# Second attention: bias add and row maximum in one VectorE operation a head, a job ahead; scores by row groups; division after the values

**Trace summary.** How to read it: one execution, slowest core, us unless ns; L and a number is a source line. 1 busy time by engine, 2 the same in 40 slices (tenths; PEclk the granted TensorE clock), 3 DMA queues, 4 the chain that set the end, 5 groups by cost and what they waited for, 6 DMA issues and landing times.

```text
span 2391.5 us, 81638 instructions
## 1 busy us (share of the span) xinstructions
PE 2271.0 (95%) x34944; PEld 1573.3 (66%) x34944; DVE 1760.3 (74%) x2707; ACT 1380.1 (58%) x2778; POOL 1595.7 (67%) x931
## 2 busy tenths in 40 slices
PE   7789999999999999999999999999987888889998
PEld 5456666666666666666666666666655666657776
DVE  3678888888888788878887888888846888853332
ACT  2256666666666666666666666666644666643442
POOL 1298888988898889888988888898833132201111
PEclk9799999999999999999999999999987999989999
DMA  4011112111221112211121112111121000000000
GB/s 116 3 38 36 32 34 67 44 34 31 60 53 33 32 36 60 52 32 36 44 59 40 36 32 61 49 37 32 33 77 48 1 1 2 1 1 1 5 5 9
DMA packets 77303, 83.91 MB, mean 35 GB/s; under 512 B 24964, under 2 KB 48786, under 8 KB 76946
## 3 DMA queue, kind: packets, MB, share of 16 engines
q1 hardware_dynamic: 76946, 78.70, 12.9%
HBM read 26.56 MB, written 1.07 MB: 12 GB/s over the span
## 4 chain that ended last, share of the span: by engine, by line
PE 63%; DVE 19%; issue 10%; ACT 5%; POOL 2%; SPq 0%; ACTq 0%; DMA 0%; POOLq 0%; DVEq 0%
PE bank L565 8%; PE bank L646 7%; PE bank L658 6%; DVE n L1288 5%; PE lnbank L586 4%; PE obank L635 4%; ACT qk L950 3%; PE bank L576 3%; PE obank L627 3%; PE sbank L602 3%; PE bank L666 3%; PE obank L612 3%; PE obank L868 2%; PE sbank L868 2%; PE sbank L791 2%
## 5 line engine op out<-in xcount | busy, mean ns | idle before, releaser
L1281 DVE TENSOR_TENSOR qk<-bank,tab 128x1024 f32<-128x1024 f32 x384 | 468.8, 1221 | 193.6 <-ACT qk L950 193.5
L1601 POOL TENSOR_TENSOR rn<-n2m,cst 128x16 f32<-128x16 f32 x192 | 562.5, 2930 | 16.0
L1597 POOL TENSOR_TENSOR qk<-qk 128x1024 f32<-128x1024 f32 x192 | 454.4, 2366 | 157.9 <-DVE qk L1281 157.9
L950 ACT ACTIVATE qk<-bank 128x512 f32<-128x512 f32 x384 | 226.9, 591 | 313.8 <-PE bank L565 313.8
L565 PE MATMUL bank<-wqk,xs 128*128 128x512 f32 x768 | 404.9, 609 | 1.4 <-ACT qT L968 0.7
L1605 POOL TENSOR_TENSOR qk<-qk,rn 128x1024 f32<-128x1024 f32 x192 | 365.1, 1902 | 28.2 <-POOL rn L1601 0.9
L576 PEld LDWEIGHTS bank<-cst,qk 128*128 128x128 f32 x1536 | 191.7, 141 | 215.1 <-issue 170.7
L576 PE MATMUL bank<-cst,qk 128*128 128x128 f32 x1536 | 232.3, 274 | 10.8 <-POOL qk L1605 10.7
L1288 DVE TENSOR_REDUCE n<-qk 128x16 f32<-128x1024 f32 x192 | 232.1, 1209 | 0.0
L1609 POOL TENSOR_TENSOR lnr<-lnv,cst 128x2 f32<-128x2 f32 (+1 forms) x76 | 54.2, 713 | 248.4 <-DVE lnv L1165 248.4
L586 PE MATMUL lnbank<-wv,xs 128*64 128x512 f32 x768 | 207.2, 618 | 0.0
(11 more groups left out here) (362 smaller groups left out, 4239.3 us busy)
## 6 DMA issues: line engine op xcount, KB each, us to landing
vp<-vp SPq DMA_DIRECT2D x672, 65.0 KB, 2.0
wqk<-in_L_ffn_Wqkv SPq DMA_DIRECT2D x24, 256.0 KB, 3.6
wv<-in_L_ffn_Wqkv SPq DMA_DIRECT2D x6, 512.0 KB, 4.2
wo<-in_L_ffn_Wo SPq DMA_DIRECT2D x6, 512.0 KB, 4.2
xs<-Z SPq DMA_DIRECT2D x48, 64.0 KB, 2.4
xs<-Z SPq DMA_DIRECT2D x48, 63.8 KB, 2.1
vp<-in_L_ffn_w SPq DMA_DIRECT2D x1, 2048.0 KB, 13.2
mw<-in_L_ffn_w SPq DMA_DIRECT2D x8, 256.0 KB, 6.8
```

The lines of the kernel that those rows point to most:

```text
L1281: tt(qk[:, both, :].rearrange("p o (h d) -> p o h d", d=DH), heads(bank[c % 2][:, :]).unsqueeze(1).broadcast_to([P, 2, PAIRS, DH]), table. ...
L1597: tt(direct, direct, swapped, ALU.add).then_inc(sum_done, 1)
L1601: tt(rn[:, m % 2, :], n2m[:, :], const("mhalf"), ALU.pow).then_inc(rn_done, 1)
```

**Timings so far.**

| what | value |
|---|---|
| time, median of 3 runs | 2390.89 us |
| time of the profiled execution | 2393.39 us |
| its span | 2391.5 us |
| busy share of the span: PE, DVE, ACT, POOL | 95%, 74%, 58%, 67% |
| mean granted TensorE clock | 0.973 |

**Reference program.**

```python
def _L1_attn_ref(x, Wq, Wk, Wv, Wo, rel_emb):
    B, S, D, H = (2, 256, 128, 16)
    HD = D // H
    ...
    q = q * cos + _rotate_half(q) * sin
    k = k * cos + _rotate_half(k) * sin
    ...
    bias = rel_emb[buckets].transpose(2, 0, 1)[None]
    scores = jnp.einsum('bhqd,bhkd->bhqk', q, k) / sqrt(HD) + bias
    causal = jnp.tril(jnp.ones((s, s), dtype=bool))
    scores = jnp.where(causal, scores, jnp.float32(-1000000000.0))
    attn = jax.nn.softmax(scores, axis=-1)
    ctx = jnp.einsum('bhqk,bhkd->bhqd', attn, v)
    ctx = ctx.transpose(0, 2, 1, 3).reshape(b, s, d)
    return ctx @ Wo
...
x = x + _layernorm(_L1_attn_ref(_layernorm(x, axis=-1), L1_attn_Wq, L1_attn_Wk, L1_attn_Wv, L1_attn_Wo, L1_attn_rel_emb), axis=-1)
```

**Patch.** The score banks become one quad of four banks: a set of scores (three jobs: the four heads y, y+4, y+8, y+12, both row halves) is computed at once, each head from a 32-partition slice of the queries and keys. For each head one VectorE operation adds the bias and takes the row minimum of the negated sum; it runs one slot ahead. The values of all heads accumulate into one bank; they are divided by the row sums once a sequence, after the values, with the inverses spread by two transposes. The output projection is one matmul where it was four. VectorE makes every third of the copies of turned probabilities, ScalarE the others. The slots run on from one sequence into the next (12 a sequence, 16 in the last). The bias table is loaded into a tile of its own early in the program, and the second expert weights take its former place. Of the removed lines, those of the functions shown above are left out here.

```diff
-JOBS = [job for n in range(0, H, 4)
-        for job in ((0, range(n, n + 4)), (1, range(n, n + 2)), (1, range(n + 2, n + 4)))]
+JOBS = [job for y in range(4)
+        for job in ((0, range(y, H, 4)), (1, range(y, H // 2, 4)), (1, range(H // 2 + y, H, 4)))]
...
+        quad = ctx.enter_context(nc.psum_tensor("quad", [P, 4, 512], F32))
+        sbank, obank = quad[:, 0:2, :], quad[:, 2:4, :]
         bank += [sbank[:, 0, :], sbank[:, 1, :]]
-        obank = ctx.enter_context(nc.psum_tensor("obank", [P, 2, 512], F32))
...
-        bias = [f[:, 0:PAIRS * S].rearrange("p (h t) -> p h t", h=PAIRS) for f in (kTf, tabf)]
+        mw2 = [f[:, 0:NE * EF // 2].rearrange("p (e c n) -> p e c n", e=NE // 2, c=4) for f in (kTf, tabf)]
...
+            sp.dma_start(bias[:, :, :], bass.AP(relu_dram.ap().tensor, 0, [[1, P], [384, H], [1, S]])).then_inc(rel_in, 16)
...
+                pe.wait_ge(s3["ot"], b + 1)
+                nc.tensor.matmul(lnbank[:, S:2 * S], s3wo, s3ot, start=True, stop=True).then_inc(s3["y"], 1)
...
+            def scores3(b, odd, y):
+                if y == 0:
+                    pe.wait_ge(s3["qk"], 2 * b + 2)
+                    pe.wait_ge(s3["qm"], b + 1)
+                wait(pe, s3["mx"], NJ * b + 3 * y)
+                for r in range(2):
                     w = P * (r + 1)
+                    for g in range(4):
+                        rows = slice(WIN * g, WIN * g + WIN)
+                        mm = nc.tensor.matmul(quad[:, g, P * r:P * r + w], qm[rows, odd, y, r * P:r * P + P],
+                                              s3k[odd][rows, 0:w], start=True, stop=True)
+                mm.then_inc(s3["full"], 1)
+            def turn3(n):
+                pe.wait_ge(s3["px"], n + 1)
+                wait(pe, s3["pts"], n)
+                for q in range(4):
+                    mm = nc.tensor.transpose(bank[2][:, q * P:q * P + P], s3px[n % 3][:, q * P:q * P + P], ident)
+                mm.then_inc(s3["ptf"], 1)
+            def placed(odd, kb, h):
+                lo = WIN * h + WIN - HD - HD * (h % 4)
+                return vs[:, odd, kb, :, :].rearrange("p h n -> p (h n)")[:, lo:lo + WIN]
+            def weigh3(n):
+                b, m = n // NJ, n % NJ
+                r, heads = JOBS[m]
+                y = m // 3
+                pe.wait_ge(s3["pts"], n + 1)
+                if m == 0:
+                    pe.wait_ge(s3["v"], b + 1)
+                    wait(pe, s3["ot"], b - 1)
+                lo = r * P
+                for kb in range(r + 1):
+                    for x, h in enumerate(heads):
+                        row, q = WIN * (h // 4), x * (r + 1) + kb
+                        mm = nc.tensor.matmul(bank[b % 2][row:row + WIN, lo:lo + P], placed(b % 2, kb, h),
+                                              pT[:, n % 2, q * P:q * P + P], start=(m == 0), stop=(y == 3 and kb == r),
+                                              skip_group_check=True)
+                mm.then_inc(s3["pv"], 1)
+            def spread_inverses(b):
+                pe.wait_ge(s3["rdb"], b + 1)
+                pe.wait_ge(s3["raw"], b + 1)
+                for r in range(2):
+                    mm = nc.tensor.transpose(bank[b % 2][:, r * P:r * P + P], rdw[:, b % 2, r * P:r * P + P], ident)
+                mm.then_inc(s3["rdw"], 1)
             def step3(b, odd, next_batch, batch_before):
                 u = 3 * b + (LN_S3 + 1)
+                for m in range(NJ if next_batch else NJ + 4):
+                    n = NJ * b + m
+                    if 2 <= n <= NJ * B + 1:
+                        turn3(n - 2)
+                    if m in (2, 5, 8):
+                        scores3(b, odd, m // 3 + 1)
+                    if m == NJ - 1 and next_batch:
+                        scores3(b + 1, 1 - odd, 0)
+                    if 3 <= n <= NJ * B + 2:
+                        weigh3(n - 3)
                     if next_batch:
                         prepare(b + 1, m, u if batch_before else LN_S3 + 2)
                     if batch_before:
+                        finish(b - 1, m, u + 2 if next_batch else u)
+                    if m == 3 and batch_before:
+                        spread_inverses(b - 1)
+                    if m == 15:
+                        spread_inverses(b)
...
+            def take_turned3(n):
+                act.wait_ge(s3["ptf"], n + 1)
+                wait(act, s3["pv"], n - 1)
+                nc.scalar.copy(pT[:, n % 2, :], bank[2][:, :]).then_inc(s3["pts"], 1)
+            def exps3(b, m):
+                n = NJ * b + m
+                r, heads = JOBS[m]
+                w = P * (r + 1)
+                act.wait_ge(s3["mx"], n + 1)
+                wait(act, s3["ptf"], n - 2)
+                if m == 0:
+                    wait(act, s3["rdn"], b - 1)
+                for x, h in enumerate(heads):
+                    last = nc.scalar.activation(s3px[n % 3][:, x * w:x * w + w], s3sh[n % 3][:, x * w:x * w + w], ACT.Exp,
+                                                bias=mx[:, n % 3, x:x + 1], scale=-1.0,
+                                                accum_out=dn[:, b % 2, H * r + h:H * r + h + 1])
+                last.then_inc(s3["px"], 1)
+            def take_raw(b):
+                act.wait_ge(s3["pv"], NJ * b + NJ)
+                wait(act, s3["ot"], b)
+                nc.scalar.copy(s3raw.rearrange("p (r t) -> p r t", r=2),
+                               bank[b % 2][:, 0:S].rearrange("p (r t) -> p r t", r=2)[:, :, ::-1]).then_inc(s3["raw"], 1)
             def step3(b, odd, next_batch, batch_before):
                 u = 3 * b + (LN_S3 + 1)
+                for m in range(NJ if next_batch else NJ + 4):
+                    n = NJ * b + m
+                    if m < NJ:
+                        exps3(b, m)
+                    if batch_before:
+                        finish(b - 1, m - 1, u + 2 if next_batch else u)
                     if next_batch:
+                        prepare(b + 1, 1 - odd, m - 1, u if batch_before else LN_S3 + 2)
+                    if m == 3 and batch_before:
+                        take_raw(b - 1)
+                    if m == 15:
+                        take_raw(b)
+                    if 2 <= n <= NJ * B + 1 and n % 3 != 2:
+                        take_turned3(n - 2)
...
+            def shift3(b, m):
+                n = NJ * b + m
+                r, heads = JOBS[m]
                 w = P * (r + 1)
+                dve.wait_ge(s3["full"], 4 * b + m // 3 + 1)
+                wait(dve, s3["px"], n - 2)
+                for x, h in enumerate(heads):
+                    last = nc.vector.tensor_tensor_reduce(out=s3sh[n % 3][:, x * w:x * w + w], in0=quad[:, h // 4, P * r:P * r + w],
+                                                          in1=bias[:, h, S - w:S], scale=-1.0, scalar=3e38, op0=ALU.add,
+                                                          op1=ALU.min, accum_out=mx[:, n % 3, x:x + 1])
+                last.then_inc(s3["mx"], 1)
+            def invert(b):
+                dve.wait_ge(s3["px"], NJ * b + NJ)
+                nc.vector.reciprocal(rdn[:, b % 2, :], dn[:, b % 2, :]).then_inc(s3["rdn"], 1)
+                dve.wait_ge(s3["rdn"], b + 1)
+                wait(dve, s3["rdw"], b - 1)
+                nc.vector.tensor_copy(rdw[:, b % 2, :].rearrange("p (h d) -> p h d", d=HD),
+                                      rdn[:, b % 2, :].unsqueeze(2).broadcast_to([P, 2 * H, HD])).then_inc(s3["rdb"], 1)
+            def divide3(b):
+                dve.wait_ge(s3["rdw"], b + 1)
+                wait(dve, s3["y"], b)
+                tt(s3ot.rearrange("p (r t) -> p r t", r=2), s3raw.rearrange("p (r t) -> p r t", r=2),
+                   bank[b % 2][:, 0:S].rearrange("p (r t) -> p r t", r=2)[:, :, ::-1], ALU.mult).then_inc(s3["ot"], 1)
+            def take_turned3(n):
+                dve.wait_ge(s3["ptf"], n + 1)
+                wait(dve, s3["pv"], n - 1)
+                nc.vector.tensor_copy(pT[:, n % 2, :], bank[2][:, :]).then_inc(s3["pts"], 1)
             def step3(b, odd, next_batch, batch_before):
                 u = 3 * b + (LN_S3 + 1)
+                for m in range(NJ if next_batch else NJ + 4):
+                    n = NJ * b + m
+                    if m < NJ - 1:
+                        shift3(b, m + 1)
+                    if m == NJ - 1 and next_batch:
+                        shift3(b + 1, 0)
+                    if 2 <= n <= NJ * B + 1 and n % 3 == 2:
+                        take_turned3(n - 2)
+                    if m == 2 and batch_before:
+                        invert(b - 1)
+                    if m == 14:
+                        invert(b)
                     if next_batch:
                         prepare(b + 1, 1 - odd, m, u if batch_before else LN_S3 + 2)
                     if batch_before:
                         finish(b - 1, m, u + 2 if next_batch else u)
+                    if m == 3 and batch_before:
+                        divide3(b - 1)
+                    if m == 15:
```

(141 more changed lines are left out.)

27 lines of the change are left out of this document (6 added, 21 removed).

**Effect.** The kernel now needs 3.2% less time.

| | before | after |
|---|---|---|
| time, median | 2390.47 us (4 runs, 2388.97 to 2390.89) | 2315.01 us (4 runs, 2311.15 to 2315.71) |
| ratio | 1 | 0.9682, 95% interval 0.9665 to 0.9699 |
| profiled execution: time, span | 2393.39, 2391.5 us | 2315.71, 2313.9 us |
| first to last exponential of the second attention | 1816.1 to 2120.4, 304.3 us | 1816.3 to 2041.2, 224.9 us |
| busy of 160 us (1860 to 2020): PE, DVE, ACT | 140.0, 134.5, 100.6 us | 137.7, 105.8, 115.8 us |

The kernel became 75.5 us faster. The spans differ by 77.6 us and the stretch from the first to the last exponential by 79.4 us, so the stage holds the whole gain; its drain gives back about 2 us (2391.5 - 2120.4 = 271.1 us from the last exponential to the end before, 2313.9 - 2041.2 = 272.7 us after).

What follows compares the result with a forecast made beforehand. The prediction took VectorE, with TensorE close behind, to bound the second attention: a sequence falls from 38.4 to 29 us, eight save 75 us, less a few for clock and bias load, giving 2320 us, range 2290 to 2355.

Steps and rivals of the forecast that it cites:

- The pace: Second attention: VectorE sets the pace, TensorE close behind; a sequence of 12 jobs falls from 38.4 us to 29 us.
- The sum: Second attention: VectorE falls to about 24 us a sequence; score waits of about 1 us come four times; sequence 29 us.
- The late division: Second attention, VectorE: the product of 0.72 us a job goes; a late division of about 1 us a sequence comes.
- The fused operation: Second attention, VectorE: 32 fused operations a sequence cost 11 us, plus 3 us allowed for reading out the maxima.
- The scores: Second attention, TensorE: four heads in separate row groups overlap, saving about 9 of 13 us a sequence.
- The single quad: Second attention: VectorE waits at every third job for a whole set of scores, about 1 us four times a sequence.
- The prediction's way to the slower side: Second attention: fused operations at half speed (22 us), row groups not overlapping; sequence some 45 us, kernel about 2440; slower: 0.05.
- The copies: Second attention, a sequence: four copies add 2.8 us to VectorE; ScalarE gives up four of 0.58 us, falling to about 21.5.
- The small terms: Whole kernel: a few us taken off the 75 us gain for a lower granted clock and the early bias load.

**Why the prediction was right in the total, and where its steps missed.**

The main cause: the change takes work off VectorE and off TensorE in a loop in which the two wait for each other, and both were needed. With all of VectorE's work put back the kernel took 2394.8 us, no faster than before (2389.4). With the score matmuls back on all 128 partitions it took 2366.4 us, so 51 of the 75 us were gone. With both put back it took 2460.4 us: the new order alone, with the old amounts of work, costs some 71 us (at a granted clock of 0.87 over 1860 to 2020 us, against 0.95 before), and the gain is what the lighter work brings on top of that.

A set below is the scores of three jobs, which fill the four score banks (the quad) at once; a sequence has four sets.

- The pace. The prediction said that VectorE sets the pace of the second attention at 38.4 us a sequence, with TensorE close behind, and that a sequence would fall to 29 us. It fell to 28.2 us (51 jobs in 120 us), and the kernel to 2315.0 us where 2320 was forecast. For the kernel before the order of the two engines holds: in the chain of waits (the work that ended last, followed back) from 1880 to 2000 us VectorE has 46% and TensorE 37%. In the kernel after it is turned round, TensorE 53% and VectorE 25%.
- The sum. The sequence was put together as about 24 us of VectorE's work and 4 us of waits for the scores. Its own terms give 25.4 us of work (32.8 less 25.2, plus 14, 2.8 and 1), not 24; a saving that it did not name, 12 small reciprocals a sequence of about 0.16 us each, covers the difference. Measured are 18.6 us of work and 4.0 us of waits for the scores. Another 5.6 us are waits for TensorE's norms and projections (24.0 us in 120), which the prediction had at nothing. The work was too large by about as much as these waits were too small, so that the sequence came out right is in part luck.
- The late division. It was counted as 0.72 us of product a job saved. Putting the product back alone cost 52.6 us (2367.7 us), the largest single part of the 80 us that all of VectorE's work cost. Its work is about 8 us a sequence (96 products of 0.72 us are 69 us in all), so about three quarters of it showed: the product stood between the exponentials and the transposes, and the transposes ahead of the next scores. The granted clock fell from 1.00 to 0.86 in that run as well, and its share is not known.
- The fused operation. The term of 14 us a sequence was mis-sized. It was taken from whole durations, 0.41 and 0.27 us, with 3 us for reading the maxima. The durations are 0.42 and 0.285 us, but back-to-back operations start 0.34 and 0.21 us apart, and the accumulator read (82 ns) hides under the next one. 16 times 0.34 and 16 times 0.21 are 9 us. The Trainium skill, "Vector Engine (DVE) Microarchitecture Reference", section 5.2, gives 1.0417 ns a column and about 75 ns an instruction after overlap, measured at 1024 to 8192 columns. An estimate from these figures is 208 ns for 128 columns and 342 ns for 256; the trace agrees with 0.21 and 0.34 us. VectorE so fell to 18.6 us a sequence (105.8 us of 160, times 28.2) and not to 24. With add and maximum as two operations the kernel took 2336.8 us, so the fused form brings 22 us.
- The scores. The prediction had four heads in separate row groups save 9 us of TensorE a sequence. The 16 records of a set take 0.94 us; over all partitions they take 2.82 us (37.5 us for 213 records at full clock), 3.0 times as long. The Trainium skill, "TensorE: Matmul & The Clock Gate", section "Measured speedup vs the span model", has 3.07 for four row tiles of 512 columns; the trace has nearly the same, 3.0, at 128 and 256 columns. TensorE fell to 24.3 us a sequence, forecast 23.
- The single quad. A wait of about 1 us at each set was forecast, and measured (17.1 us for 17 sets). The prediction's way to the slower side had slow fused operations and scores that do not overlap, in series behind the quad. It said some 45 us a sequence and 2440 us, though its own terms, 13 and 35 us in series, are 48 us, which would be 2468 us. The run with both kinds of work put back, 2460 us, shows that such a series does form when the work is heavy.
- The copies. The prediction booked the third of the copies as relief for ScalarE. This step failed. The copies cost VectorE 2.8 us a sequence, and the transposes behind them wait for them 11.5 us in 120. With all copies on ScalarE the kernel took 2306.8 us, 8.2 us less than with the third on VectorE.
- The small terms. A few us were taken off for a lower granted clock and for the early load of the bias table. The clock rose from 0.95 to 1.00 over 1860 to 2020 us and was lower at the start of the stage (0.82 against 0.88 over 1820 to 1860 us); over the whole stage it was 0.94 before (1816 to 2120 us) and 0.95 after (1816 to 2041 us), so the lower clock did not come. What the clock is worth here was not measured. The stage starts at 1816.3 us as it did (1816.1), so the early load costs nothing that shows.

The parts do not add up by themselves: division 53, fused form 22, copies -8 make 66 us, and all three together cost 80. The run with all three put back has a granted clock of 0.87 where the kernel after has 1.00 and the one with two operations 0.98; that this makes up the difference is argued from the rows and not shown. A second quad, which would tell the price of the single one, was not tried.

**What to carry to other kernels.**

Where two engines stand in one loop over a single buffer, count what each puts in series between two fills of the buffer, not only each engine's busy time: here 69 us of products put back cost 53 us of the kernel, and 55 us of scores cost 51. An operation between two stages of a chain (a division ahead of a transpose) is worth moving behind the chain even where the engine that does it seems to have room (VectorE was busy for 106 us of 160 after the change). And a copy that is moved to a less busy engine inherits that engine's order: look at what it will stand behind before counting it as relief. That the copies cost 8 us is measured; that their place in the order is the reason was read from the waits.

**What the runs showed of the hardware.**

- Back-to-back VectorE operations with no wait between them overlap, those with an accumulator too. In the timeline of the kernel after (start, us, engine, line, operation):

```profile
1903.03 0.29 DVE L1471 CUSTOM_DVE_ANT_0 sh<-quad,bias 128x128 f32<-128x128 f32 x1
...
1903.24 0.08 DVE L1471 DVE_READ_ACCUMULATOR2_ANT mx<- 128x1 f32 x1
1903.24 0.29 DVE L1471 CUSTOM_DVE_ANT_0 sh<-quad,bias 128x128 f32<-128x128 f32 x1
```

Each starts 0.21 us after the one before, though each lasts 0.29 us, and the read of the first one's minimum starts together with the second. The plain copy that follows, 0.69 us long, is followed by the next operation after 0.60 us. Where an operation had a semaphore wait for the one before it, as the maximum behind the add, it started 0.73 us after an add of 0.69 us. Durations of short operations therefore overstate what a row of them costs.

- The granted clock fell where VectorE's product was put back. Over 1860 to 2020 us, the kernel with the scores over all partitions, the one with all of VectorE's work and these scores put back, and the one with add and maximum as two operations:

```profile
1860.00:2020.00 160.00, 143.31 (x1134) 107.09 (x1133) 85.79 (x391) 91.65 (x350) 19.27 (x23) 1.00 0.01 1
1860.00:2020.00 160.00, 123.44 (x815) 90.50 (x815) 101.77 (x208) 77.29 (x271) 13.10 (x16) 0.87 0.00 1
1860.00:2020.00 160.00, 126.45 (x1266) 84.06 (x1262) 123.46 (x232) 103.30 (x392) 20.81 (x26) 0.98 0.01 1
```

The kernel after held 1.00 with TensorE busy 137.7 us; the three with VectorE's product back had 0.86 to 0.87 with 127.5, 116.7 and 123.4 us; the one with two operations had 0.98 with 126.5 us. Busy time alone does not order them. The same 16 score records took 1.64 us at a granted clock of 0.50 and 0.91 us at 1.00, both in the kernel with all of VectorE's work put back, so that a slower VectorE made TensorE slower too.
